# Softmax denominators of an attention and expert kernel: from ones matmuls to running sums on VectorE

### What does this kernel compute?

```python
scores = jnp.einsum('bhsd,bhtd->bhst', q, k) * scale
attn = jax.nn.softmax(scores, axis=-1)
o = jnp.einsum('bhst,bhtd->bhsd', attn, v_c)      # 8 heads, 2048 keys
...
g = jax.nn.relu(jnp.einsum('btd,edf->btef', x, wg))
p = jnp.einsum('btd,edf->btef', x, wp)
all_out = jnp.einsum('btef,efd->bted', g * p, wo) # 8 experts, the 2 best of each token are used
...
return x + attention(xn) + experts(xn)
```

### What does the change do?

For the key tiles of units 2 to 7 and the last ten of unit 1, the four ones matmuls are left out. VectorE adds the exponentials of each such key tile, elementwise over the key tiles, into `acc` in float32 (two adds of 128x1024 per tile). At the unit's end `acc` is split into two bf16 parts (a rounded copy, and the remainder), which are written over the four halves of `Eb`; eight ones matmuls then sum the 128 keys of both parts into bank 7, behind the rest block. The copies of banks 6 and 7 move from behind down block 0 to behind block 1 and go into the same space of `Eb`. ScalarE waits, before it writes a half of `Eb`, for the sum that read it. Buffers that this frees or needs are placed over others.

```diff
             def values(u, kt):
                 for b, w in ((6, S["ckt"][:, kt, :]), (7, S["onesb"][:, 0:32])):
+                    if b == 7 and summed(u, kt):
+                        continue
                     for j in range(4):
...
+            def denominators(u):
+                t.wait_ge(m["v_zh"], 2 * u)
+                for half in range(2):
+                    for j in range(4):
+                        mm = t.matmul(pb[32 * j:32 * j + 32, 7 * 512:8 * 512], S["onesb"][:, 0:32],
+                                      S["Eb"][:, 2 * half + j // 2, (j % 2) * 512:(j % 2 + 1) * 512],
+                                      start=(half == 0 and u >= 2), stop=(half == 1))
+                mm.then_inc(m["t_zs"], 1)
...
                     if JORD[q] == 4:
                         down_rest(e, q)
+                        if u is not None:
+                            denominators(u)
...
+            def add_keys(u, kt):
+                n2 = 2 * (16 * u + kt)
+                k = sums_before(u, kt)
+                first = kt == (K1 if u == 1 else 0)
+                for p in range(2):
+                    a = S["acc"][:, p, :]
+                    v.wait_ge(m["s_ex"], n2 + p + 1)
+                    if first:
+                        v.tensor_copy(a, S["Eb"][:, (n2 + p) % 4, :]).then_inc(m["v_za"], 1)
+                    else:
+                        v.wait_ge(m["v_za"], k + p - 1)
+                        v.tensor_tensor(a, a, S["Eb"][:, (n2 + p) % 4, :], ALU.add).then_inc(m["v_za"], 1)
+
+            def split_sums(u):
+                v.wait_ge(m["t_pv"], 16 * (u + 1))
+                v.wait_ge(m["v_za"], sums_before(u + 1, 0))
+                v.tensor_copy(S["Eb"][:, 0:2, :], S["acc"]).then_inc(m["v_zh"], 1)
+                v.wait_ge(m["v_zh"], 2 * u - 1)
+                v.tensor_tensor(S["Eb"][:, 2:4, :], S["acc"], S["Eb"][:, 0:2, :], ALU.subtract).then_inc(m["v_zh"], 1)
...
             for e in range(E):
                 for ft in range(16):
...
+                    if 0 < ft <= len(kts):
+                        add_keys(u, kts[ft - 1])
+                if len(kts) == 16:
+                    add_keys(u, 15)
                 hidden_rest(e)
+                if u is not None:
+                    split_sums(u)
                 for q in range(5):
                     add_expert(e, q)
...
-                    if q == 0 and e in UNIT_OF:
-                        copy_unit(UNIT_OF[e])
+                    if q == 1 and u is not None:
+                        copy_unit(u)
...
             def exp(n2):
+                u, kt, p = n2 // 32, n2 % 32 // 2, n2 % 2
+                if u >= 2 and kt == 0 and p == 0:
+                    s.wait_ge(m["v_un"], u)
+                if kt >= 2 and summed(u, kt - 2):
+                    s.wait_ge(m["v_za"], sums_before(u, kt - 2) + p + 1)
```

More of the change, by code:

```diff
@@ L44 @@
              + ["w%d" % i for i in range(NW)]
-             + ["t_pre", "t_tr", "t_pj", "t_tm", "t_q", "t_s", "t_pv", "t_uz", "t_gt", "t_wp",
+             + ["t_pre", "t_tr", "t_pj", "t_tm", "t_q", "t_s", "t_pv", "t_gt", "t_wp",
                 "t_x", "t_r", "t_hr", "s_rr", "v_rr", "v_hr", "t_g", "t_p", "t_o", "t_wf", "t_y",
                 "v_pre", "v_st", "v_nm", "v_tr", "v_tm", "v_q", "v_uz", "v_rz", "v_un", "v_g", "v_t",
-                "v_h", "v_x", "v_ea", "v_y", "v_wt",  "v_zf", "v_wc", "v_rt", "v_ob", "v_ls", "p_mv", "p_wm", "v_tk", "s_tr", "v_fl", "v_fl2", "t_zf",
+                "v_h", "v_x", "v_ea", "v_y", "v_wt",  "v_za", "v_zh", "t_zs", "v_zf", "v_wc", "v_rt", "v_ob", "v_ls", "p_mv", "p_wm", "v_tk", "s_tr", "v_fl", "v_fl2", "t_zf",
                 "s_sd", "s_xn", "s_pj", "s_ex", "s_g", "s_relu", "s_uz", "v_er", "v_wl", "s_rs", "p_r"]
@@ L110, in key_tiles, with summed, sums_before @@
     return list(range(K1 if e == 0 else 0, 16))
+def summed(u, kt):
+    return u >= 2 or (u == 1 and kt >= K1)
+def sums_before(u, kt):
+    return 2 * len([1 for u2 in range(u + 1) for k in range(16) if (u2, k) < (u, kt) and summed(u2, k)])
 def next_unit(e):
@@ L248, in build_nc @@
             ("qt", [128, 2, 2, 512], BF16), ("Eb", [128, 4, 1024], BF16),
-            ("ucp", [128, 512], F32), ("zcp", [128, 512], F32), ("rz", [128, 512], F32),
+            ("acc", [128, 2, 1024], F32),
             ("un", [128, 2, T], BF16), ("zst", [128, 16], F32),
@@ L252, in build_nc @@
             ("la", [128, 128], F32), ("gex", [128, 128], F32), ("gs", [128, 16, 8], F32), ("cs", [128, 4, 8], F32),
-            ("oh", [128, 2, 128], F32), ("gk", [128, 128], F32), ("wr", [128, 128], F32), ("selb", [128, 128], BF16), ("rk", [128, 128], F32),
+            ("oh", [128, 2, 128], F32), ("gk", [128, 128], F32), ("rk", [128, 128], F32),
             ("lst", [128, 40], I32), ("lsts", [128, 40], I32), ("lz", [128, 40], F32), ("wl", [128, 2, 5], F32),
@@ L278, in build_nc @@
         xsw = S["moe"][:, 16 * CAP:16 * CAP + 5 * RW].bitcast(F32).rearrange("p (j d) -> p j d", j=5)[:, :, D // 2:]
+        u0 = S["moe"][:, 0:3072].bitcast(F32).rearrange("p (k q) -> p k q", k=3)
+        S["wr"] = S["rl"].rearrange("p a b -> p (a b)").bitcast(F32)[:, 0:128]
+        S["selb"] = S["rl"][:, 1, 0:128]
+        uE = S["Eb"].rearrange("p a b -> p (a b)").bitcast(F32).rearrange("p (k q) -> p k q", k=4)
         yg = [S["yg"][:, j, :] for j in range(4)]
@@ L1213, in evac_q, with finish_first @@
                 v.tensor_copy(S["qt"][:, u % 2, :, :].rearrange("p a b -> p (a b)"), slot(k)).then_inc(m["v_q"], 1)
-            def copy_unit(u):
[L1216 to L1220, removed]
+            def finish_first():
+                v.wait_ge(m["s_uz"], 2)
+                v.reciprocal(u0[:, 2, :], u0[:, 1, :]).then_inc(m["v_rz"], 1)
+                v.wait_ge(m["v_rz"], 1)
+                v.tensor_tensor(S["un"][:, 0, 0:512], u0[:, 0, :], u0[:, 2, :], ALU.mult).then_inc(m["v_un"], 1)
+                v.reduce_max(S["zst"][:, 0:1], u0[:, 1, :], axis=AX.X)
+                v.tensor_reduce(S["zst"][:, 8:9], u0[:, 1, :], axis=AX.X, op=ALU.min)
@@ new lines, in split_sums @@
+            def split_sums(u):
[4 more added lines that the diff above has]
+                v.tensor_tensor(S["Eb"][:, 2:4, :], S["acc"], S["Eb"][:, 0:2, :], ALU.subtract).then_inc(m["v_zh"], 1)
+            def copy_unit(u):
+                v.wait_ge(m["t_zs"], u)
+                v.tensor_copy(uE[:, 0, :], bank(6)).then_inc(m["v_uz"], 1)
+                v.tensor_copy(uE[:, 1, :], bank(7)).then_inc(m["v_uz"], 1)
@@ L1222, in finish_unit @@
             def finish_unit(u):
                 qb, gg = u // 2, u % 2
[L1224 to L1230, removed]
+                v.wait_ge(m["v_uz"], 2 * u)
+                v.reduce_max(S["zst"][:, u:u + 1], uE[:, 1, :], axis=AX.X)
@@ L1231, in finish_unit @@
+                v.tensor_reduce(S["zst"][:, 8 + u:9 + u], uE[:, 1, :], axis=AX.X, op=ALU.min)
+                v.reciprocal(uE[:, 2, :], uE[:, 1, :]).then_inc(m["v_rz"], 1)
+                v.wait_ge(m["v_rz"], u + 1)
+                v.tensor_tensor(S["un"][:, gg, qb * 512:(qb + 1) * 512], uE[:, 0, :], uE[:, 2, :], ALU.mult
                                 ).then_inc(m["v_un"], 1)
-                v.reduce_max(S["zst"][:, u:u + 1], S["zcp"], axis=AX.X)
-                v.tensor_reduce(S["zst"][:, 8 + u:9 + u], S["zcp"], axis=AX.X, op=ALU.min).then_inc(m["v_rz"], 1)
@@ L1318, in _ @@
                     evac_q(1, WHERE[("Q", 1)])
-                    finish_unit(0)
+                    finish_first()
             def evac_rows(e, j):
@@ L1365, in _ @@
             for e in range(E):
+                u = UNIT_OF.get(e)
+                kts = key_tiles(e)
                 for ft in range(16):
@@ L1391, in _ @@
                         set_flag()
-                    if q == 0 and e in UNIT_OF:
-                        copy_unit(UNIT_OF[e])
-                    if q == 2 and e in UNIT_OF:
-                        finish_unit(UNIT_OF[e])
+                    if q == 1 and u is not None:
+                        copy_unit(u)
+                    if q == 2 and u is not None:
+                        finish_unit(u)
             v.wait_ge(m["v_fl"], 1)
@@ L1538, in _ @@
                     s.wait_ge(m["t_pv"], 16)
-                    s.activation(out=S["ucp"], in_=bank(6), func=AF.Copy).then_inc(m["s_uz"], 1)
-                    s.activation(out=S["zcp"], in_=bank(7), func=AF.Copy).then_inc(m["s_uz"], 1)
+                    s.wait_ge(m["xw"], NT * 16)
+                    s.activation(out=u0[:, 0, :], in_=bank(6), func=AF.Copy).then_inc(m["s_uz"], 1)
+                    s.activation(out=u0[:, 1, :], in_=bank(7), func=AF.Copy).then_inc(m["s_uz"], 1)
             for e in range(E):
```

### Where does the old version spend its time?

One profiled execution on the slowest core, in us unless ns is written; L12 is line 12 of the kernel. 1 busy time (PEld: TensorE's weight loads), 2 busy tenths in 40 slices (PEclk: granted clock), 3 DMA queues, 4 the chain that ended last, 5 costly groups with the idle time before them and its releaser, 6 DMA issues.

```text
span 1053.3 us, 16859 instructions; the slowest of 8 cores (1043.7 to 1053.3 us)
## 1 busy us (share of the span) xinstructions
PE 984.8 (94%) x6283; PEld 411.0 (39%) x6283; DVE 348.1 (33%) x554; ACT 383.0 (36%) x472; POOL 219.3 (21%) x245
## 2 busy tenths in 40 slices
PE   5687799999689999999999999999999999999996
PEld 2342243444223443344333433344334433444442
DVE  5945521252031531134221611152312511162231
ACT  3757745103235125521444045513453055401110
POOL 4320420223011221213122131123021122111111
PEclk8989799999989999999999999999999999999998
DMA  9699599999999979967999979887998899697911
GB/s 267 193 226 242 121 149 162 211 152 160 213 236 181 176 169 205 169 105 180 195 225 192 179 148 191 163 137 175 218 196 179 170 164 190 126 199 168 218 66 63
DMA packets 79159, 186.38 MB, mean 177 GB/s; under 512 B 7615, under 2 KB 7871, under 8 KB 79039
## 3 DMA queue, kind: packets, MB, share of 16 engines
q0 software_dynamic: 65056, 146.72, 77.2%
q1 hardware_dynamic: 11952, 38.44, 11.1%
q10 hardware_dynamic: 2064, 0.07, 0.1%
HBM read 250.44 MB, written 38.86 MB: 275 GB/s over the span
## 4 chain that ended last, share of the span: by engine, by line
PE 83%; DMA 9%; DVE 3%; ACT 2%; issue 2%; SPq 1%; DVEq 0%; ACTq 0%; POOL 0%; POOLq 0%
PE psum L825 40%; PE psum L858 21%; PE psum L717 6%; PE psum L703 6%; DMA y<-s_ring 3%; DMA y<-s_yg,s_lsts 3%; PE psum L835 3%; DMA s_yg<-y 2%; PE psum L815 1%; PE psum L873 1%; ACT s_Eb L1505 1%; DVE s_yg L1242 1%; PE psum L727 1%; SPq L336 1%; PE psum L585 1%
## 5 line engine op out<-in xcount | busy, mean ns | idle before, releaser
L825 PE MATMUL psum<-s_xT,s_ring 128*128 128x512 bf16 x2048 | 461.6, 380 | 0.8 <-DVE s_xT L1325 0.8
L1505 ACT ACTIVATE s_Eb<-psum 128x1024 bf16<-128x1024 f32 x256 | 248.3, 1026 | 172.7 <-PE psum L705 172.4
L825 PEld LDWEIGHTS psum<-s_xT,s_ring 128*128 128x128 bf16 x2048 | 191.8, 98 | 260.5 <-issue 43.9
L1371 DVE TENSOR_TENSOR s_moe<-s_rl,psum 128x512 bf16<-128x512 bf16 x128 | 88.1, 688 | 433.4 <-PE psum L825 433.4
L858 PE MATMUL psum<-s_ring,s_moe 128*128 128x512 bf16 x1024 | 227.4, 379 | 0.0
L1551 ACT ACTIVATE s_rl<-psum 128x512 bf16<-128x512 f32 x128 | 76.6, 598 | 329.3 <-PE psum L825 329.2
L858 PEld LDWEIGHTS psum<-s_ring,s_moe 128*128 128x128 bf16 x1024 | 97.5, 98 | 119.5 <-issue 6.8
L703 PE MATMUL psum<-s_qt,s_P 64*128 64x512 bf16 x256 | 81.6, 390 | 16.6 <-DVE s_yg L1257 15.0
L705 PE MATMUL psum<-s_qt,s_kk 64*128 64x512 bf16 x256 | 81.9, 391 | 0.0
L1242 DVE SCALAR_TENSOR_TENSOR s_yg<-psum,s_wl,s_yg 128x1024 f32<-128x1024 f32 x32 | 41.0, 1282 | 94.9 <-PE psum L858 94.8
L471 POOL DMA_INDIRECT y<-s_yg,s_lsts x32 | 31.6, 988 | 194.7 <-DVE s_yg L1242 180.0
(11 more groups left out here) (187 smaller groups left out, 610.1 us busy)
## 6 DMA issues: line engine op xcount, KB each, us to landing
s_ring<-wg POOLq DMA_DIRECT2D x32, 1024.0 KB, 19.0
s_ring<-wp POOLq DMA_DIRECT2D x32, 1024.0 KB, 28.1
s_ring<-wexp POOLq DMA_DIRECT2D x32, 1024.0 KB, 27.7
s_ring<-x SPq DMA_DIRECT2D x16, 512.0 KB, 13.2
y<-s_ring SPq DMA_DIRECT2D x16, 512.0 KB, 26.1
s_yg<-y SPq DMA_DIRECT2D x16, 512.0 KB, 14.0
y<-s_yg SPq DMA_DIRECT2D x16, 512.0 KB, 9.4
xn_rows<-s_moe SPq DMA_DIRECT2D x16, 256.0 KB, 6.8
```

The source lines that it names most:

```text
L825: mm = t.matmul(bank(2 * k + i), wt[:, c % 4, (ft % 8) * 128:(ft % 8 + 1) * 128], S["xT"][:, c, 0:TC], start=(c == 0), stop=(c == 7))
L1371: v.tensor_tensor(hT[:, ft, 0:TC], S["rl"][:, n % 2, :], bank(2 * k + 1), ALU.mult).then_inc(m["v_h"], 1)
L1505: s.activation(out=S["Eb"][:, n2 % 4, :], in_=slot(WHERE[("S", n2)]), func=AF.Exp, scale=SC).then_inc(m["s_ex"], 1)
```

### How long did it take before?

| what | value |
|---|---|
| median, lowest, highest of 3 runs | 1054.56, 1053.83, 1083.59 us |
| profiled execution: span of its slowest core (its own time is not listed apart) | 1053.3 us |
| spans of the eight cores | 1043.7 to 1053.3 us |
| TensorE matmuls busy | 984.8 us (94%) |
| VectorE busy | 348.1 us (33%) |
| ScalarE busy | 383.0 us (36%) |
| GpSimd busy | 219.3 us (21%) |
| TensorE's share of the chain that ended last | 83% |
| granted TensorE clock, share of full speed, mean | 0.974 |

### Did it help?

New time over old: 1.0115, so slower.

The kernel takes 1067.3 us (median of 4 runs, 1066.68 to 1070.05) against 1056.47 us before (median of 4 runs, 1053.83 to 1083.59): ratio 1.0115, 95% interval 1.0094 to 1.0136. It is slower by 1.2%.

What follows compares the result with a forecast made beforehand. The prediction took TensorE to bound the kernel in the expert stage; minus 22 to 29 us of matmuls and plus 21 to 29 us of closing matmuls and longer waits sum to nearly nothing: 1054 us, range 1040 to 1070.

Steps and rivals of the forecast that it cites:

- prediction of no change: Whole kernel: 1054 us; chance 0.80 within 2%, 0.08 faster and 0.12 slower by over 2%.
- 16 key tiles without ones matmuls: Expert-stage loop: four ones matmuls are worth 0.21 to 0.27 us per key tile, 22 to 29 us over 106 tiles.
- longer wait for VectorE: Between the loops: TensorE's wait for the first output addition grows by 2.4 to 3.6 us, 17 to 25 over seven units.
- eight closing ones matmuls, at full clock: Unit's end: seven units pay about 0.55 us each for their closing eight matmuls, 4 us.
- the strongest way to a slower time: After each longer wait: TensorE's granted clock falls, some 3 us per unit more, about 1078 us; slower by over 2% 0.12.
- nearly nothing: Whole kernel: the sum of minus 22 to 29 us gain and plus 21 to 29 us cost.
- DMA has room: Whole kernel: DMA, like ScalarE, was said to have room; no size given.
- VectorE's adds in the loop fit: Key-tile loop: two 128x1024 adds per key tile, about 1.22 us each, fit in the loop.

### Why the prediction of no change was wrong

**The main cause.** The change takes 3 us per expert from TensorE's loop and puts 4.4 us at each expert's end: VectorE, with four adds and the split in front of it, makes the first output addition late. TensorE stands idle for 3.15 us instead of 0.8 before the rest block, which needs that addition, and then runs part of the next blocks at 1.2 GHz. With only the adds of key tile 14 moved into VectorE's idle time before that, the kernel took 1043.7 and 1047.4 us instead of 1067.3, with the same work; that is faster than the kernel before (1053.9 to 1060.2 us on the same chip). Experts 2 to 6 lose 7.4 us in this way. Expert 1 takes 3.9 us more: its end costs 3.5, in the same way, and its loop, which waits for transfers in its middle, gains nothing.

The time lies within the forecast range, at its slower side, 13 us from the 1054 that was named. The terms for a middle expert (2, 4 or 6), forecast and measured:

| term | forecast, us | measured, us |
|---|---|---|
| 16 key tiles without ones matmuls | -3.4 to -4.3 | -3.0 (16 x 0.21, less about 0.4 at the blocks behind) |
| longer wait for VectorE | +2.4 to +3.6 | +2.35 |
| eight closing ones matmuls, at full clock | +0.55 | +0.43 |
| lowered clock behind the wait | none | +1.65 (0.69 rest block, 0.42 ones, 0.54 down block) |
| sum | -1.4 to +0.8 | +1.4; the periods show +1.2 to +1.3 |

- **The step that failed: the clock was left out of the sum.** The forecast added up the matmul time saved, the closing matmuls and the longer wait. That the wait would also lower the clock stood beside the sum, as the strongest way to a slower time, at some 3 us per unit and 1078 us in all; no row was named for that price, and seven times 3 us on 1054 is 1075. The lowered clock came at nearly every expert end, 44 of 48 over the eight cores and experts 1 to 6, at about half that price, 1.65 us. With the wait filled by 13 matmuls and nothing else changed, the kernel took 1059.8 and 1060.2 us, 1.54 us less per expert. Without this term the sum of a middle expert is -0.2 us, the forecast "nearly nothing", and with the wait filled these experts took 0.2 us less than before the change.
- **The wait was right in place and cause, and at the low end of its range.** The forecast held that the rest block would need the slot of the first down block, and that four adds and the split would stand before the addition that frees it; the trace shows both. The forecast charged seven units; expert 0's end, behind only ten key tiles, waits 1.2 us and has no such loss, so six pay. 2.35 us is at the low end because the cast of the split took 1.22 us and not up to 2.4. The working is less exact than its result: 12 us for TensorE and 15 to 16 for VectorE, less the old wait of 0.8, give 2.2 to 3.2 us and not 2.4 to 3.6, and from the end of the last product the trace has TensorE ready after 10.5 us and the addition done after 13.4. VectorE's time holds 2.85 us of waiting for ScalarE that the forecast did not name, and it was there that the two adds fitted. The Trainium skill, "VectorE: DVE Perf Modes", in its section on the perf-mode tier table, gives 1227 ns for a float32 copy of 2048 elements and 2293 ns for a float32 operation on two tensors of that size. The two operations of the split come within 10 ns of these, at 1217 and 2293 ns, though both write bf16 and the second also reads bf16.
- **The gain was read well, but at its upper end too large.** The forecast took the second group of four matmuls to be worth 0.21 to 0.27 us and not half of 0.55; 0.21 holds. Not seen: part of it comes back in the block that follows, and the forecast counted all 106 tiles, though expert 1 takes no less time ahead of its down blocks (96.9 us with the ones matmuls only left out, 96.5 before), with waits for transfers in its middle. With the ones matmuls left out and nothing put in their place the kernel gained 11 us, of which experts 2 to 6 gave 13.2 and expert 0 1.7, while expert 1, at whose end rows came late, took 3.4 back.
- **"DMA has room" is wrong for expert 1.** Its middle is set by output rows that are written and read back: in the kernel before TensorE already waits 11.3 us for them there (median of the cores). Its period varied from 127 to 142 us over the cores of the six traces. After the change the part of it ahead of the down blocks took 97.4 us instead of 96.5, and there the adds cost once: TensorE waits 1.8 us for a VectorE product ahead of an output projection, on every core of the three kernels with adds and on none of the others. How much of the rest is chance is open.
- **VectorE's adds in the loop fit otherwise, as forecast**: 1219 ns each, and the loop has the same period of 4.43 us with them and, with the ones matmuls only left out, without them.

### What carries over to other kernels?

Work that is moved to an idle engine must be asked where its last piece lands: here 28 of a unit's 32 adds cost the loop nothing, and the last four with the split decided the result. Price a longer wait of TensorE twice, for its length and for the clock behind it, and look for an idle stretch of the receiving engine just ahead; putting two adds there was worth 3.6 us per expert, more than the wait alone. And where one stage waits for transfers, count the gains ahead of it apart: here expert 1 passed none of them on.

### What did the runs show of the hardware?

- With idle waits of 3.1 to 3.2 us at the ends of experts 1 to 6, the granted clock fell to 1.2 GHz behind 44 of 48 in the changed kernel, and behind 32 of 48 in the kernel before with VectorE held up (waits of 3.1 us, one of 3.4). Most stretches lasted 3.4 us, four of the latter kernel 6.8. At the ends of experts 2 to 6 in the other traces, with waits of 0.3 to 1.3 us, it did not fall.
- A fall of 3.4 us cost 1.4 to 2.0 us of matmul time. Thirteen matmuls on constants in the wait kept the clock at 2.4 GHz on all cores.
- Eight matmuls of 128x32 weights and 512 columns, each group of four writing the four quarters of the output partitions, took 0.55 us, four took 0.33; the first group after another kind of matmul is the dear one, the second costs 0.21. Eight behind the rest block, which is made of the same groups, took 0.43.
- Taking such a group away lengthened the rest tokens' up block behind it from 1.77 to 1.91 us, with and without the adds on VectorE.
